# One 1024-column gelu per MLP tile, doubled inner buffers, and GpSimd work in the MLPs and on the second keys

## The edit

- MLP, gelu: `up` fills two neighbouring banks, and one gelu of 1024 columns reads both, in place of two of 512.
- MLP, inner buffers: `hr`, `hq` and `hq_t` have two buffers each; `hid` has six in place of seven.
- MLP, engines: GpSimd does the rounding (`round_hid`) of blocks 2, 5, 8, 11 and 14, and the conversion to bf16 (`quant_hid`) of ten blocks, all but 0, 3, 6, 9, 12 and 15. ScalarE and VectorE keep the others. Tables name the engine of each block.
- Second attention: `place_k1` goes from VectorE (one instruction of 512 columns) to GpSimd (two of 256).
- Expert layer: the two picks and their sum, three VectorE instructions, become two.
- The orders of all five engines are laid anew, and with them the banks that each step uses.

```diff
@@ -55,9 +55,17 @@
 XN_BUFS = 4
 XR_BUFS = 3
 XT_BUFS = 16
-HID_BUFS = 7
+HID_BUFS = 6
+HR_BUFS = 2
+ROUNDED_BY = "AAPAAPAAPAAPAAPA"
+CUT_BY = "DPPDPPDPPDPPDPPD"
 CONSTS = 15
 TURNS = 3
+
+
+def nth(table, b):
+
+    return table[:b + 1].count(table[b])
 
 
 def landed(b, moves=1):
...
@@ -192,9 +199,9 @@
         xr = sb("xr", [P, XR_BUFS, D])
         xq = sb("xq", [P, XR_BUFS, D], BF16)
         xq_t = sb("xq_t", [P, XT_BUFS, FT, P], BF16)
-        hr = sb("hr", [P, HID])
-        hq = sb("hq", [P, HID], BF16)
-        hq_t = sb("hq_t", [P, HT, P], BF16)
+        hr = sb("hr", [P, HR_BUFS, HID])
+        hq = sb("hq", [P, HR_BUFS, HID], BF16)
+        hq_t = sb("hq_t", [P, HR_BUFS, HT, P], BF16)
         y = sb("y", [P, 2, D])
 
 
...
@@ -609,6 +615,19 @@
                 pool.tensor_scalar(v1[:, b % V1_BUFS, :, 0:DH], kv_in[:, b % KV_BUFS, 0, :].rearrange("p (h d) -> p h d", d=DH),
                                    attn_gamma_all[:, 0:1], 1.0, ALU.mult, ALU.mult).then_inc(v1_placed, 1)
 
+            def place_k1(b):
+                n = b % K1_BUFS
+                pool.wait_ge(kv_landed[b % KV_BUFS], (b // KV_BUFS + 1) * 16)
+                if b == 0:
+                    pool.wait_ge(keep_ready, 1)
+                if b >= K1_BUFS:
+                    for k in range(FT):
+                        for h in range(2):
+                            pool.wait_ge(st1_ready[k][h], (b - K1_BUFS + 1) * HALF)
+                for e in range(E):
+                    pool.tensor_scalar(k1[:, n, e, :], kv_in[:, b % KV_BUFS, 1, :], keep[:, e:e + 1], 1.0, ALU.mult,
+                                       ALU.mult).then_inc(k1_placed, 1)
+
             def mask0(b, h):
                 pool.wait_ge(exp0_done[h], b + 1)
...
@@ -723,6 +741,20 @@
                 pool.tensor_scalar(dequant[:, b, 1:2], amax_c[:, b, 1:2], w_mean[:, 1:2], 1.0, ALU.mult,
                                    ALU.mult).then_inc(dequant_hid_done, 1)
 
+            def round_hid(b):
+                pool.wait_ge(scale_hid_done, b + 1)
+                if b >= HR_BUFS:
+                    pool.wait_ge(hq_done[CUT_BY[b - HR_BUFS]], nth(CUT_BY, b - HR_BUFS))
+                pool.tensor_scalar(hr[:, b % HR_BUFS, :], hid[:, b % HID_BUFS, :], qscale[:, b, 1:2], ROUND, ALU.mult,
+                                   ALU.add).then_inc(hr_done["P"], 1)
+
+            def quant_hid(b):
+                pool.wait_ge(hr_done[ROUNDED_BY[b]], nth(ROUNDED_BY, b))
+                if b >= HR_BUFS:
+                    pool.wait_ge(hq_turned, b - HR_BUFS + 1)
+                n = b % HR_BUFS
+                pool.tensor_scalar(hq[:, n, :], hr[:, n, :], ROUND, 127.0, ALU.subtract, ALU.min).then_inc(hq_done["P"], 1)
+
             def add_output(b):
                 pool.wait_ge(y_scaled, b + 1)
...
@@ -1235,22 +1298,23 @@
                 last.then_inc(xq_turned, 1)
                 hold((at,), (xq_copied, b + 1))
 
-            def up(b, n, at):
+            def up(b, at):
                 if b == 0:
                     pe.wait_ge(wq_step, 4)
                 pe.wait_ge(xq_copied, b + 1)
-                claim(at)
-                for f in range(FT):
-                    last = pe.matmul(ps[:, at, :], xq_t[:, b % XT_BUFS, f, :], w1_q[:, f, n * BANK:(n + 1) * BANK],
-                                     start=(f == 0), stop=(f == FT - 1))
-                last.then_inc(hid_ready[n], 1)
-                hold((at,), (gelu_done[n], b + 1))
+                claim(at, at + 1)
+                for n in range(2):
+                    for f in range(FT):
+                        last = pe.matmul(ps[:, at + n, :], xq_t[:, b % XT_BUFS, f, :], w1_q[:, f, n * BANK:(n + 1) * BANK],
+                                         start=(f == 0), stop=(f == FT - 1))
+                last.then_inc(hid_ready, 1)
+                hold((at, at + 1), (gelu_done, b + 1))
 
             def turn_hid(b, at):
-                pe.wait_ge(hq_done, b + 1)
+                pe.wait_ge(hq_done[CUT_BY[b]], nth(CUT_BY, b))
                 claim(at)
                 for k in range(HT):
-                    last = pe.transpose(tiles_bf16(at)[:, k, :], hq[:, k * P:(k + 1) * P], ident_bf[:, :])
+                    last = pe.transpose(tiles_bf16(at)[:, k, :], hq[:, b % HR_BUFS, k * P:(k + 1) * P], ident_bf[:, :])
                 last.then_inc(hq_turned, 1)
                 hold((at,), (hq_copied, b + 1))
 
@@ -1258,137 +1322,139 @@
                 pe.wait_ge(hq_copied, b + 1)
                 claim(at)
                 for k in range(HT):
-                    last = pe.matmul(ps[:, at, 0:D], hq_t[:, k, :], w2_q[:, k, :], start=(k == 0), stop=(k == HT - 1))
+                    last = pe.matmul(ps[:, at, 0:D], hq_t[:, b % HR_BUFS, k, :], w2_q[:, k, :], start=(k == 0), stop=(k == HT - 1))
                 last.then_inc(y_ready, 1)
                 hold((at,), (y_scaled, b + 1))
 
-            turn_q0(0, 1)
...
-            def gelu(b, n, at):
-                act.wait_ge(hid_ready[n], b + 1)
+            def gelu(b, at):
+                act.wait_ge(hid_ready, b + 1)
                 act.wait_ge(dequant_in_done, b + 1)
                 if b >= HID_BUFS:
-                    act.wait_ge(hr_done, b - HID_BUFS + 1)
-                    act.wait_ge(amax_hid_done, b - HID_BUFS + 1)
-                act.activation(hid[:, b % HID_BUFS, n * BANK:(n + 1) * BANK], ps[:, at, :], ACT.Gelu,
-                               scale=dequant[:, b, 0:1]).then_inc(gelu_done[n], 1)
+                    before = b - HID_BUFS
+                    act.wait_ge(hr_done[ROUNDED_BY[before]], nth(ROUNDED_BY, before))
+                    act.wait_ge(amax_hid_done, before + 1)
+                act.activation(hid[:, b % HID_BUFS, :], wide(at).rearrange("p m c -> p (m c)"), ACT.Gelu,
+                               scale=dequant[:, b, 0:1]).then_inc(gelu_done, 1)
 
             def round_hid(b):
                 act.wait_ge(scale_hid_done, b + 1)
-                if b >= 1:
-                    act.wait_ge(hq_done, b)
-                act.activation(hr[:, :], hid[:, b % HID_BUFS, :], ACT.Identity, scale=qscale[:, b, 1:2],
-                               bias=round_all[:, :]).then_inc(hr_done, 1)
+                if b >= HR_BUFS:
+                    act.wait_ge(hq_done[CUT_BY[b - HR_BUFS]], nth(CUT_BY, b - HR_BUFS))
+                act.activation(hr[:, b % HR_BUFS, :], hid[:, b % HID_BUFS, :], ACT.Identity, scale=qscale[:, b, 1:2],
+                               bias=round_all[:, :]).then_inc(hr_done["A"], 1)
 
             def scale_output(b, at):
...
-            def pick1_(b):
-                dve.wait_ge(index_f_done, b + 1)
-                dve.wait_ge(gates_done, b)
-                if b == 0:
-                    dve.wait_ge(consts_ready, CONSTS)
-                dve.tensor_scalar(pick1[:, :], iota8[:, :], top_if[:, 0:1], 1.0, ALU.is_equal, ALU.mult).then_inc(pick1_done, 1)
-
             def pick2_(b):
                 dve.wait_ge(index_f_done, b + 1)
                 dve.wait_ge(e2_ready, b + 1)
                 dve.wait_ge(gates_done, b)
+                if b == 0:
+                    dve.wait_ge(consts_ready, CONSTS)
                 dve.tensor_scalar(pick2[:, :], iota8[:, :], top_if[:, 1:2], e2[:, :], ALU.is_equal, ALU.mult).then_inc(pick2_done, 1)
 
             def gates_(b):
-                dve.wait_ge(pick1_done, b + 1)
                 dve.wait_ge(pick2_done, b + 1)
-                dve.tensor_tensor(gates[:, :], pick1[:, :], pick2[:, :], ALU.add).then_inc(gates_done, 1)
+                dve.wait_ge(gated_done, b)
+                dve.scalar_tensor_tensor(out=gates[:, :], in0=iota8[:, :], scalar=top_if[:, 0:1], in1=pick2[:, :],
+                                         op0=ALU.is_equal, op1=ALU.add).then_inc(gates_done, 1)
 
             def gated_(b, at):
...
             def quant_hid(b):
-                dve.wait_ge(hr_done, b + 1)
-                if b >= 1:
-                    dve.wait_ge(hq_turned, b)
-                dve.tensor_scalar(hq[:, :], hr[:, :], ROUND, 127.0, ALU.subtract, ALU.min).then_inc(hq_done, 1)
+                dve.wait_ge(hr_done[ROUNDED_BY[b]], nth(ROUNDED_BY, b))
+                if b >= HR_BUFS:
+                    dve.wait_ge(hq_turned, b - HR_BUFS + 1)
+                n = b % HR_BUFS
+                dve.tensor_scalar(hq[:, n, :], hr[:, n, :], ROUND, 127.0, ALU.subtract, ALU.min).then_inc(hq_done["D"], 1)
 
             def copy_hid(b, at):
                 dve.wait_ge(hq_turned, b + 1)
-                if b >= 1:
-                    dve.wait_ge(y_ready, b)
-                dve.tensor_scalar(hq_t[:, :, :], tiles_bf16(at), -128.0, None, ALU.max).then_inc(hq_copied, 1)
+                if b >= HR_BUFS:
+                    dve.wait_ge(y_ready, b - HR_BUFS + 1)
+                dve.tensor_scalar(hq_t[:, b % HR_BUFS, :, :], tiles_bf16(at), -128.0, None, ALU.max).then_inc(hq_copied, 1)
 
...
+            keep_amax_in(13)
+            dequant_in(12)
             keep_amax_hid(0)
```

(295 more changed lines are left out.)

1660 lines of the change are left out of this document (714 added, 946 removed).

## The program it belongs to

```python
x = x + L0_xattn(_layernorm(x), ctx, ctx)     # 16 heads of 16, four causal chunks of 128 keys, no projections
x = x + L0_ffn(_layernorm(x), ...)            # base linear + top-2 of 8 experts, LoRA rank 16
x = x + L1_xattn(_layernorm(x), ctx, ctx, gamma)   # 8 heads, over the columns, softmax over 256 keys
x = x + L1_ffn(_layernorm(x), w1, w2, gamma)  # the MLP:

def activation_quant(x):
    scale = 127.0 / jnp.maximum(jnp.max(jnp.abs(x), axis=-1, keepdims=True), 1e-05)
    return jnp.clip(jnp.round(x * scale), -128.0, 127.0) / scale
...
h = bit_linear(rms_norm(x, gamma), w1)        # 256 -> 1024, activation_quant and ternary weights
h = jax.nn.gelu(h, approximate=False)
return bit_linear(h, w2)                      # 1024 -> 256
```

## The kernel as it stood

| | before |
|---|---|
| median of 3 runs | 339.58 us |
| the profiled execution, its own time | 341.23 us |
| its span in the profile | 339.5 us |
| TensorE busy | 302.1 us (89%) |
| VectorE busy | 281.0 us (83%) |
| ScalarE busy | 234.4 us (69%) |
| GpSimd busy | 202.9 us (60%) |
| granted TensorE clock, mean | 0.996 |

### One profiled run, no edit

One profiled execution on the slowest core, in us unless ns is written; L12 is line 12 of the kernel. 1 busy time (PEld: TensorE's weight loads), 2 busy tenths in 40 slices (PEclk: granted clock), 3 DMA queues, 4 the chain that ended last, 5 costly groups with the idle time before them and its releaser, 6 DMA issues.

```text
span 339.5 us, 10665 instructions
## 1 busy us (share of the span) xinstructions
PE 302.1 (89%) x3724; PEld 190.8 (56%) x3730; DVE 281.0 (83%) x646; ACT 234.4 (69%) x373; POOL 202.9 (60%) x443
## 2 busy tenths in 40 slices
PE   0889789999999999998999999999999998777874
PEld 0566555665556655665666656567664553354553
DVE  7777789977888997888788899887799773999992
ACT  1236854566679677776766767677757689999993
POOL 6643978734676666465738486556555531558455
PEclk9999999999999999999999999999999999999998
DMA  6762040001123122113130302021011202120022
GB/s 212 247 218 87 0 126 17 2 3 64 35 81 97 28 74 63 38 45 116 48 93 20 111 19 67 18 68 64 18 49 56 74 16 69 48 65 33 17 73 99
DMA packets 22452, 22.72 MB, mean 67 GB/s; under 512 B 6144, under 2 KB 18048, under 8 KB 22400
## 3 DMA queue, kind: packets, MB, share of 16 engines
q1 hardware_dynamic: 22400, 22.04, 20.3%
HBM read 15.61 MB, written 6.42 MB: 65 GB/s over the span
## 4 chain that ended last, share of the span: by engine, by line
PE 41%; issue 14%; DVE 9%; POOL 8%; ACT 8%; DMA 4%; SPq 1%; POOLq 0%; ACTq 0%; DVEq 0%
PE ps L1122 7%; PE ps L1146 5%; PE ps L1179 5%; PE ps L1103 4%; PE ps L1214 4%; ACT p L1725 4%; DMA rz_all<-rz_kept 3%; PE ps L1078 3%; PE ps L1166 3%; DVE max L2176 2%; PE ps L1151 2%; POOL xs L729 2%; PE ps L1227 1%; ACT wide_rows L1762 1%; PE ps L1189 1%
## 5 line engine op out<-in xcount | busy, mean ns | idle before, releaser
L1725 ACT ACTIVATE p<-ps 128x1024 f32<-128x1024 f32 x64 | 64.3, 1022 | 31.7 <-PE ps L1151 31.4
L2176 DVE TENSOR_REDUCE max<-ps 128x4 f32<-128x1024 f32 x64 | 77.0, 1217 | 11.1 <-PE ps L1122 10.5
L1146 PE MATMUL ps<-q,k 32*128 32x256 f32 x512 | 64.0, 397 | 0.3 <-ACT p L1725 0.3
L1122 PE MATMUL ps<-k,q 32*128 32x512 f32 x256 | 63.2, 626 | 0.8 <-ACT p L1725 0.3
L2169 DVE TENSOR_REDUCE max<-ps 128x8 f32<-128x1024 f32 x32 | 38.7, 1218 | 11.2 <-PE ps L1078 10.3
L615 POOL TENSOR_SCALAR_AFFINE_SELECT p<-p 128x1024 f32<-128x1024 f32 x32 | 35.4, 1112 | 18.9 <-ACT p L1677 18.9
L1146 PEld LDWEIGHTS ps<-q,k 32*128 32x128 f32 x512 | 40.6, 184 | 10.8 <-DVE max L2176 3.7
L1677 ACT ACTIVATE p<-ps 128x1024 f32<-128x1024 f32 x32 | 32.1, 1023 | 11.9 <-PE ps L1108 11.7
L1078 PE MATMUL ps<-k,q 32*128 32x256 f32 x256 | 34.5, 440 | 0.6 <-ACT q L1665 0.3
L1179 PE MATMUL ps<-p,v 128*32 128x256 f32 x512 | 32.7, 383 | 0.6 <-ACT p L1725 0.6
L1103 PE MATMUL ps<-q,k 32*128 32x128 f32 x512 | 30.4, 301 | 1.3 <-ACT max_t L1671 1.1
(11 more groups left out here) (134 smaller groups left out, 674.2 us busy)
## 6 DMA issues: line engine op xcount, KB each, us to landing
kv_in<-in_kv SPq DMA_DIRECT2D x16, 256.0 KB, 3.2
u_kept<-u SPq DMA_DIRECT2D x16, 256.0 KB, 2.2
k<-in_kv SPq DMA_DIRECT2D x32, 64.0 KB
wide_rows<-in_w SPq DMA_DIRECT2D x4, 512.0 KB, 7.8
rz_all<-rz_kept SPq DMA_DIRECT2D x16, 128.0 KB
uz<-u_kept SPq DMA_DIRECT2D x32, 64.0 KB
out<-xs SPq DMA_DIRECT2D x16, 128.0 KB, 1.7
xs<-in_x SPq DMA_DIRECT2D x1, 768.0 KB, 5.8
```

Of the source, the lines that this page charges most:

```text
L1122: pe.matmul(ps[:, at + m, :], q1[rows, b % Q_BUFS, f * P:(f + 1) * P], k1[rows, n, :, :].rearrange("p e l -> p (e l)"), start=True, stop=True,
L1146: pe.matmul(ps[:, at + m, e * D:(e + 1) * D], k1[rows, n, e, k * P:(k + 1) * P], q1[rows, b % Q_BUFS, :], start=(e == 0), stop=True, skip_ ...
L1725: act.activation(p1[:, k, h * HALF:(h + 1) * HALF, :, :].rearrange("p i e q -> p (i e q)"), wide(at).rearrange("p m c -> p (m c)"), ACT.Ex ...
L2176: dve.tensor_reduce(max1[:, f, h * HALF:(h + 1) * HALF, :].rearrange("p i e -> p (i e)"), wide(at).rearrange("p m (e k) -> p (m e) k", k=D ...
```

## On the chip

Slower: a run takes 5.6% more time than it did.

| | before | after |
|---|---|---|
| median, runs | 339.77 us, 4 runs | 358.84 us (356.93 to 360.77), 4 runs |
| ratio to before, 95% interval | | 1.0561 (1.0522 to 1.0599) |
| span of the profiled execution | 339.5 us | 355.2 us |
| table load of gelu starts (the attentions' exponentials are done) | 282.8 us | 276.0 us |
| from there to the end | 56.7 us | 79.2 us |

The account below looks back on a forecast made before the run. TensorE was taken to bound the attentions and ScalarE the MLPs, with VectorE next. Gains of 1 us in the attentions and 4.5 us in the MLPs gave 339.6 - 5.5 = 334 us, range 329 to 339.5.

Parts of the forecast that it names:

- the price of the conversions on GpSimd: MLPs: fifteen GpSimd instructions of 1024 columns, conversions included, at about 1.11 us each, add 16.7 us to GpSimd.
- The rival: MLPs: GpSimd's cost grows with columns to 1.64 us, fifteen take 25 us, kernel 342 us; chance of slower 0.14.
- The sums for ScalarE and VectorE: MLPs: ScalarE loses over 10 us (4.4 from gelus, 6.2 from roundings), VectorE 7.9 us from ten conversions.
- 4.5 had been expected: MLPs: a little over half of the 8 to 10 us relief is kept, 4.5 us.
- The term for the attentions: Attentions: moving second keys to GpSimd and dropping a pick gain about 1 us, TensorE being the limit.

## Looking back

### Why the prediction was wrong

**The step that failed is the price of the conversions on GpSimd.** The prediction took 1.11 us for each of fifteen new GpSimd instructions of 1024 columns (five roundings and ten conversions to bf16 in the MLPs), the price of a select of that size. For the five roundings, multiply and add, that held: 1.118 us. The ten conversions, subtract and minimum, took 3.716 us each, 37.2 us in place of 11, and held up the transposes for 19.5 us. The cause is the pair of operations in the instruction. With subtract and minimum replaced by subtract and multiply in the same place the kernel took 358.20 us and the instruction 3.744 us; with multiply and add there it took 331.18 us and 1.045 us. That is 27 us from one pair of operations, with the same orders, buffers and engines otherwise, where the change lost 19 us. This is the main cause of the slowdown, and it is shown.

**Neither the minimum, the output type nor contention is behind it.** Measured alone on GpSimd, with the other engines idle, a 128x1024 instruction took 1.044 us for multiply and add, to float32 and to bf16, and 3.62 to 3.65 us for subtract and multiply, subtract and minimum, multiply and minimum and multiply and maximum. The unchanged layout of values, multiply and multiply at 128x256, took 0.409 us, and subtract and minimum of that size 1.074 us, so multiply and add is not the only fast pair. Why the engine is fast for some pairs and slow for the others stays open; no run looked into it.

**The rival was named but too small, and for another reason.** The prediction's way to a slower kernel was a GpSimd cost that grows with the columns, 1.64 us for 1024 columns and 342 us for the kernel. The rounding of 1024 columns took 1.118 us, so there the cost did not grow so. GpSimd did become the limit of the stage (18.66 of 20 us busy, with all ten conversions in the chain of work that ended last) as it said, but through the conversions, at more than twice that price. The Trainium skill, "GPSIMD Engine Reference", section "Engine selection", has GpSimd at roughly line rate, beside VectorE, for elementwise work with one input. By that rule a conversion there would cost, as an estimate, somewhat near the 0.685 to 0.80 us that VectorE's conversion took in these kernels. Multiply and add comes near (1.044 us) and the four slow pairs do not (3.62 to 3.65 us); the measurement decides.

**The sums for ScalarE and VectorE were right, and could not show.** The prediction took over 10 us from ScalarE and 7.9 us from VectorE in the MLPs. The 16 gelus of 1024 columns kept ScalarE busy 17.2 us (16.4 had been expected, though 16 x 1.02 is 16.3; the 32 smaller ones took 20.8), and eleven roundings took 13.6 us where sixteen took 19.9. VectorE's conversions fell from sixteen to six. With the fast pair this came out: the MLP stage took 51.8 us for the 56.7 us before, 4.9 less, where 4.5 had been expected, with GpSimd busy 43.75 of it. In the changed kernel both engines often stood idle behind GpSimd, and the same stage took 79.2 us.

**The term for the attentions was mis-sized.** The prediction read TensorE's 39.05 of 40 us busy as a limit that relief of VectorE can't move, and gave 1 us. Gelu's table load, which marks the end of the attentions' work on ScalarE, came 6.8 us earlier, at 276.0 us for 282.8. Executions differ here: in the profiles of the two other kernels with the old order it came at 280.3 and 281.1 us, and in those of the three others with the new order (keys on GpSimd) at 276.1 to 277.2 us, so the gain is 3 to 7 us. In the kernel with the fast pair, the second keys put back on VectorE moved the last exponential of the first attention from 234.6 to 240.9 us (239.2 to 241.7 us in the old order), gelu's table load from 276.1 to 285.9 us and the kernel from 331.18 to 339.34 us. So within the new order, and with the keys at the places that they had on VectorE before, this gain hangs on the move of the keys; part of the 9.8 us of the table load is the place at which the last block's keys then stood, for which TensorE waited 2.2 us. Up to 276 us the trace of the kernel with keys on GpSimd has 3374 matmuls and that of the one with keys on VectorE 3276, of 3730 each, with TensorE busy 255.96 and 252.47 us: the busy share hardly differs where the progress does. How much a move of the keys would bring in the old order was not tried.

**The clock.** In the MLPs of the changed kernel the granted clock was 0.86 (276 to 300 us), 0.83 and 0.80, while TensorE was busy 17.03 of 24, 12.46 of 20 and 20.65 of 35.2 us and waited 19.5 us for the conversions; its products with the second weights took 0.340 us each, 0.273 us before the change. With the fast pair the clock was 1.00 in the stage and the product took 0.273 us again. With all conversions on VectorE the clock was 0.86 (276 to 300 us) and 0.83 (300 to 320 us) once more, and there TensorE waited too, 11.0 us for the conversions. So the lower clock came with the waits and went with them, and it came without the slow conversions on GpSimd too. No run held the clock apart from the waits; that it added little in the changed kernel is argued, not shown, from the conversions leading the chain and their own instructions accounting for 10 x (3.716 - 1.045) = 26.7 of the 27.4 us of the stage.

**What stays open.** With all sixteen conversions on VectorE the changed kernel took 343.03 us, 1% over before (ratio 1.0042 to 1.0156), though no slow conversion was left on GpSimd. Its MLP stage took 64.1 us where the one with the fast pair took 51.8. The transposes waited 11.0 us for the conversions there, and how much of the 12.3 us is the lower clock is open. The conversions stood late in VectorE's order, which had been laid out without them; whether a better place would make this version as fast was not tried.

### What to carry to other kernels

Price a move to another engine by an instruction with the same pair of operations, not only of the same opcode name and size: the profile's rows name opcode, shapes and types, but not the operations, and these changed the price by 3.5 times here. Where no row has the pair, rewrite it into one that has (subtract c is multiply by 1 and add -c; a minimum may go into an instruction with a maximum that another engine runs anyway), or measure it alone first. And an engine that is 98% busy isn't proof that its work can't go faster: compare also how many of its instructions it has done by a given time.

### What the runs showed of the hardware that was not expected

- GpSimd, two-operation scalar instruction, 128x1024 float32 in: multiply and add 1.044 us to float32 or bf16; subtract and multiply 3.646, subtract and minimum 3.624 (float32) and 3.633 (bf16), multiply and minimum 3.635, multiply and maximum 3.638 us. At 128x256 subtract and minimum took 1.074 us, and multiply and multiply 0.409 us.
- VectorE's copy from PSUM took the same with maximum alone and with maximum and minimum: 0.686 and 0.684 us for 128x1024 bf16.
- ScalarE's gelu of 128x1024 from PSUM took 1.107 us, and two of 128x512 took 2 x 0.691 = 1.38 us.
